# Mixture-of-experts blocks of an audio tower: the order of two VectorE steps, and a TensorE wait split in halves

### What does this kernel compute?

```
buf    = rows of the tokens that chose the expert           # 32 experts, up to 256 rows of 512
gu     = einsum('ech,ehf->ecf', buf, w_gate_up)             # 512 x 512 weights per expert
g, u   = split(gu, 2)
act    = silu(g) * u                                        # 256 wide
y      = einsum('eci,eih->ech', act, w_down)                # 256 x 512 weights per expert
out[t] = sum over the token's experts of weight * y
```

### What was edited?

VectorE takes the low part of the next block's gathered rows before, not after, half 1 of the next gate-up weights' low part. In part 2 of `gate_up`, TensorE waits for the two halves of the low weights one by one (before its first and its third matmul) in place of one wait for both.

```diff
@@ VectorE, expert_step
-                if_real(dve, count, e + 1, lambda b_: (low_gate_up(b_, 1), low_xeT(b_)))
+                if_real(dve, count, e + 1, lambda b_: (low_xeT(b_), low_gate_up(b_, 1)))
@@ VectorE, over_block
                 with dve.If((j + 1).n < count):
+                    low_xeT(b_ + 1)
                     low_gate_up(b_ + 1, 1)
-                    low_xeT(b_ + 1)
@@ TensorE, gate_up
-                        if part == 2 and k == 0:
-                            pe.wait_ge(wgu_lo_ready, b_.n * 2 + 2)
+                        if part == 2 and k % (KD // 2) == 0:
+                            pe.wait_ge(wgu_lo_ready, b_.n * 2 + k // (KD // 2) + 1)
```

### Where does the old version spend its time?

The page is one execution under the profiler, slowest core; times in us unless marked ns, Lnnn a source line. Parts: engine busy times, 40 slices in busy tenths (PEclk is TensorE's granted clock), DMA queues, the critical chain, the costliest instruction groups (busy, mean ns, idle before and its releaser), DMA issues.

```text
span 479.4 us, 7801 instructions
## 1 busy us (share of the span) xinstructions
PE 385.3 (80%) x1820; PEld 288.4 (60%) x1820; DVE 363.7 (76%) x784; ACT 278.3 (58%) x443; POOL 174.4 (36%) x284
## 2 busy tenths in 40 slices
PE   0789959999999999974279999999999999999100
PEld 0554428777777778753157777767677777776000
DVE  1772686799999998867678888888888888888022
ACT  2552013655655564343368888888888888886100
POOL 5100012534444443331264445454554455422200
PEclk9999979999999999977579999999999999999755
DMA  7996104637622111111059999999999999984499
GB/s 233 357 301 250 31 17 160 197 101 204 200 84 81 44 45 46 46 46 55 21 174 290 330 333 340 328 331 345 333 338 371 332 314 348 360 295 50 64 398 356
DMA packets 49528, 102.47 MB, mean 214 GB/s; under 512 B 6635, under 2 KB 7275, under 8 KB 49360
## 3 DMA queue, kind: packets, MB, share of 16 engines
q1 hardware_dynamic: 42604, 90.61, 54.4%
q0 software_dynamic: 6752, 11.15, 11.5%
q10 hardware_dynamic: 132, 0.27, 0.2%
HBM read 88.40 MB, written 19.32 MB: 225 GB/s over the span
## 4 chain that ended last, share of the span: by engine, by line
PE 19%; DVE 15%; issue 6%; DMA 5%; ACT 5%; SPq 1%; ACTq 1%; POOLq 0%; DVEq 0%
PE bank L1591 11%; DVE m_lo L1324 7%; PE bank L1615 6%; ACT w_hi L801 3%; DMA ring<-odd_sums 3%; DVE w_lo L1329 2%; DVE xT_lo L1334 2%; PE bank L1575 2%; DVE xn L1318 1%; ACT xnT L813 1%; DMA sums<-xt,row_idx 1%; DMA small<-token_rows,slot_row 1%; DVE xnT_lo L1339 1%; SPq L478 1%; DVE ring L1388 0%
## 5 line engine op out<-in xcount | busy, mean ns | idle before, releaser
L1324 DVE TENSOR_TENSOR w_lo<-ring,w_hi 128x1024 fp32r<-128x1024 f32 x38 | 46.3, 1219 | 3.3 <-DMA small<-token_rows,slot_row 3.3
L1329 DVE TENSOR_TENSOR w_lo<-ring,w_hi 128x1024 fp32r<-128x1024 f32 x37 | 45.0, 1216 | 0.0
L1324 DVE TENSOR_TENSOR m_lo<-ring,m_hi 128x1024 fp32r<-128x1024 f32 x36 | 43.9, 1218 | 0.0
L801 ACT CAST w_hi<-ring 128x1024 fp32r<-128x1024 f32 x37 | 38.4, 1039 | 0.0
L795 ACT CAST w_hi<-ring 128x1024 fp32r<-128x1024 f32 x38 | 38.1, 1057 | 0.0
L795 ACT CAST m_hi<-ring 128x1024 fp32r<-128x1024 f32 x36 | 36.1, 1056 | 0.2 <-issue 0.2
L1339 DVE TENSOR_TENSOR xnT_lo<-bank,xnT 128x256 fp32r<-128x256 f32 x37 | 15.7, 424 | 26.2 <-ACT xnT L813 25.4
L568 POOL DMA_INDIRECT small<-token_rows,slot_row x24 | 29.6, 1232 | 12.5 <-issue 12.5
L687 ACT ACTIVATE x<-xt,nm_x,rs_x 128x1024 f32<-128x1024 f32 x12 | 14.9, 1241 | 30.4 <-POOL nm_x L541 30.4
L1428 PE MATMUL bank<-w_hi,xT 128*128 128x512 f32 x96 | 28.3, 441 | 1.2 <-ACT xT L655 1.2
L1529 PE MATMUL bank<-ring 128*128 128x512 f32 x64 | 28.2, 594 | 0.0
(11 more groups left out here) (249 smaller groups left out, 1046.6 us busy)
## 6 DMA issues: line engine op xcount, KB each, us to landing
ring<-in_L_ffn_w_gate_up_dram SPq DMA_DIRECT2D x37, 1024.0 KB, 7.8
ring<-in_L_ffn_w_down_dram SPq DMA_DIRECT2D x37, 512.0 KB, 9.2
xt<-in_x_dram SPq DMA_DIRECT2D x51, 64.0 KB
sums<-h SPq DMA_DIRECT2D x12, 256.0 KB, 2.0
odd_sums<-h SPq DMA_DIRECT2D x12, 256.0 KB, 5.9
token_rows<-xf SPq DMA_DIRECT2D x11, 272.0 KB, 2.2
ring<-sums SPq DMA_DIRECT2D x4, 736.0 KB, 8.0
ring<-odd_sums SPq DMA_DIRECT2D x4, 736.0 KB, 9.3
```

The lines of the kernel that those rows point to most:

```text
L801: act_e.copy(wdn_hi[u], wdn[w]).then_inc(wdn_hi_ready, 1)
L1324: dve.tensor_tensor(wgu_lo[u][:, half, :], wgu[w][:, half, :], wgu_hi[u][:, half, :], ALU.subtract).then_inc(wgu_lo_ready, 1)
L1329: dve.tensor_tensor(wdn_lo[u], wdn[w], wdn_hi[u], ALU.subtract).then_inc(wdn_lo_ready, 1)
```

### How fast was the old version?

| | before |
|---|---|
| median of 3 runs | 482.51 us (480.82 to 483.45) |
| profiled execution: time / span | 481.23 us / 479.4 us |
| granted TensorE clock, mean of the span | 0.931 |
| busy: PE, VectorE (DVE), ScalarE (ACT) | 385.3 (80%), 363.7 (76%), 278.3 us (58%) |
| DVE low parts of gate-up weights, L1324 (even, odd), x38 and x36 | 1219 and 1218 ns each |
| DVE low part of gathered rows, L1334, x37 | 682 ns each |
| idle of PE before L1591 (parts of `gate_up`) on `m_hi,xT_lo`, released by DVE L1334 | 4.8 us |
| chain that ended last: PE, DVE, ACT, DMA | 19%, 15%, 5%, 5% |

### Faster or slower?

The edit saved 1.6% of the run time.

The kernel takes 473.97 us (median of 6 runs, 472.92 to 475.5) against 481.41 us (6 runs, 480.72 to 483.45): ratio 0.9841, 95% interval 0.9815 to 0.9866, faster by 1.6%.

The account below looks back on a forecast made before the run. It took the bound to be a ring of waits through VectorE, TensorE and ScalarE, 10.94 us every two blocks, with no engine full; 16 x 0.54 = 8.6 us, taken as 8, gave 474.5 us, range 471.5 to 480.5.

Parts of the forecast that it names:

- The price of the stop: TensorE's wait for the low rows in an odd block's gate-up: 3.42 us against the even block's 2.88, so 0.54 us.
- In an even block it doesn't wait: Gate-up in the expert blocks: TensorE waits for the low rows after part 0 in odd blocks, not in even ones.
- a ring of waits: Expert blocks: waits through VectorE, TensorE and ScalarE close every two blocks, 10.94 us, falling to 10.4 with the change.
- 16 x 0.54 = 8.6 us, taken as 8, and 474.5 us: Sum over the 16 odd expert blocks, each losing its 0.54 us wait; rounded to 8 us, giving 474.5 us.
- its 0.6 us off for a lower clock in the first pairs: First pairs of expert blocks: they run at a lower clock, so 8 us was taken instead of 8.6.
- The over blocks, which "give nothing": Over blocks, outside the 16 odd expert blocks counted: they show no such wait and so add no gain.
- Half 1 of the low weights: VectorE, odd block, after the change: this half ends at about 358.4 us, and part 2 wants it only after 359.
- VectorE's "9.6 us" busy in a pair: VectorE in two expert blocks: its busy 9.6 us stays below the new 10.4 us of a pair.
- The danger, that the weight traffic is at its limit: DMA engines, 339 GB/s: if that is their limit, the four-slot ring runs dry, about 481 us; called the lesser chance.

### Why was the prediction right, and where its reading was too narrow?

The main cause of the 1.6% is TensorE's stop in `gate_up`, once in every two expert blocks, some 0.5 us each time. `gate_up` has three parts: high rows x high weights (part 0), low rows x high weights (part 1), high rows x low weights (part 2). The stop came before part 1. VectorE made the low rows last, behind half 1 of the low weights, though TensorE wanted them first. With the new order on VectorE alone the kernel took 473.4 us, and with TensorE's parts put in VectorE's old order instead, VectorE untouched, 474.51 us; the full change took 473.97 and the kernel before 481.41.

These rows of the kernel before, an odd block and then an even one, are read in the points below. The odd block's part 0 begins at 356.93 us and the next transposes at 360.35, the even block's at 362.32 and 365.20.

```profile
356.17 0.41 DVE L1318 TENSOR_TENSOR xn<-xn,bank 128x256 f32<-128x256 f32 x1
...
356.64 0.44 PE L1600 MATMUL bank<-ident,xn 128*128 128x128 f32 x2 [0.36 <-DVE xn L1318]
...
357.64 0.68 DVE L1334 TENSOR_TENSOR xT_lo<-bank,xT 128x512 fp32r<-128x512 f32 x1
...
358.37 0.77 PEld L1591 LDWEIGHTS bank<-m_hi,xT_lo 128*128 128x128 f32 x4 [0.68 <-DVE xT_lo L1334]
...
360.97 0.42 DVE L1318 TENSOR_TENSOR xn<-xn,bank 128x256 f32<-128x256 f32 x1
...
362.19 0.38 PE L1600 MATMUL bank<-ident,xn 128*128 128x128 f32 x2
...
364.27 1.09 PE L1591 MATMUL bank<-w_lo,xT 128*128 128x512 f32 x4
```

- **The price of the stop, 0.54 us, read as the odd block's 3.42 us less the even block's 2.88, each from the first matmul of `gate_up` to the next transposes.** Right. After the change both take 2.90 us in the stretch read, and the 16 pairs of expert blocks shrank from 173.90 to 165.75 us, 0.51 us a pair. The gap that the trace puts before TensorE's matmul was only 0.25 us; its weight load (the row in which TensorE takes in the matmul's 128x128 operand, here a piece of the low rows) came after 0.68 us of idle time. Where TensorE wasn't stopped, part 1's first weight load began 0.23 us before its first matmul (353.06 and 353.29 us) while part 0 still ran; after the stop both began at 358.37. So the price was read rightly from two like stretches, and the gap alone would have given less than half. The Trainium skill, page "TensorE: Matmul & The Clock Gate", section "Step-by-step: what each phase is for", says that weight loads can be pulled ahead of matmuls in flight; the trace agrees, with those 0.23 us.
- **"In an even block it doesn't wait", taken as a trait of the even blocks.** This step was too narrow, though it cost the forecast nothing, since the change treats both parities. With the new order for odd blocks only, the kernel took 481.78 us and the stop had moved to the even ones (3.8 us of idle TensorE there, 0 in the odd); for even blocks only it took 481.63 us, with the stop in the odd ones (4.6 us). The traces show how the two halves of a pair differ. In the block that stops, TensorE comes to the transposes of the activations before VectorE has silu times up (0.36 us of waiting at 356.64 in the kernel before); from then on it follows VectorE closely, and the low rows come 1.74 us after that product (356.58 to 358.32), later than part 0 ends. In the other block, VectorE had the product ready 0.8 us before TensorE came for it (361.39 and 362.19 us), and so the rows too. That the stop itself sets TensorE back, and so gives VectorE its lead for the next block, fits both runs of one parity; no run lengthened the stop to show it by itself.
- **The gain goes round a ring of waits, through `down`, ScalarE's output and its copy of the activations to VectorE, whose idle time before the low part of the activations takes it up, down to 10.4 us a pair.** The ring is right: a pair takes 165.75 / 16 = 10.36 us, and where the chain that ended last still runs through ScalarE and VectorE, 10.33 us (first matmuls at 347.25 and 357.58 us). VectorE's idle time at that step fell from 25.4 to 16.5 us. That fall is no proof by itself: with the new order for one parity only it fell to 20.6 and 20.7 us, and the time stayed. What the forecast did not have is that in part of the stage TensorE now becomes the limit: 21.99 of 22.00 us busy, at 10.13 us a pair.
- **16 x 0.54 = 8.6 us, taken as 8, and 474.5 us.** The pairs gave 8.15 us and the medians differ by 7.44 us, but that the sum came so near is in part luck. The pairs did not gain alike: one by one they gained between 0.01 and 0.80 us, and eleven of the 16 between 0.52 and 0.80. The two that gained least (0.14 and 0.01 us) end where TensorE now stands before the first matmul of a block, 0.31 us at 326.49 and 0.43 us at 409.16, with no releaser that the profile shows. The kernel before has no such idle time ahead of these two blocks; with VectorE's order alone and with TensorE's part order alone it is there again (0.31 and 0.43, 0.27 and 0.40 us). What it is was not tried. The forecast took its 0.6 us off for a lower clock in the first pairs; only the first pair ran at one (granted clock 0.87 before, 0.85 after), and it gained 0.40 us. And 474.5 was counted from 482.51, the median of three runs; from 481.41, the median of six, the same 8 us would give 473.4.
- **The over blocks, which "give nothing".** In the one profiled pair of executions they took 0.32 us more, and the first block began 0.74 us later. Over seven profiled kernels the over blocks took 22.34 to 22.84 us and the first block began between 242.08 and 244.35 us, so neither can be put down to the change.
- **Half 1 of the low weights, ready at about 358.4, wanted "only after 359".** That time has the stop still in it. By the even block, part 2 begins 1.95 us after part 0 (362.32 and 364.27), so without the stop at 358.88 in the odd one. The conclusion stands with less room: after the change the half was ready at 353.65, and part 2 loaded its first weights at 354.00. (VectorE's "9.6 us" busy in a pair is 9.5 by the row named, 19.19 of 22.00 us over 10.94; nothing hangs on it.)
- **The danger, that the weight traffic is at its limit.** It hardly came to pass: the engines of the DMA moved 342 to 375 GB/s in the stretches of after that were read, against 325 to 369 before. Only once did ScalarE wait for weights, 1.26 us, during the first over block; that block took 6.42 us against 6.04, but 6.21 with the split wait alone, where no such wait stood.
- **The wait for the halves one by one.** The forecast gave it no term of its own, rightly: alone it gave 481.91 us, and without it the new order gave the full gain.

### What carries over to other kernels?

When one engine consumes what another makes, put the two orders side by side and make them the same; either side can be turned, and the cheaper one will do (473.4 us by the producer's order, 474.51 by the consumer's, against 481.41). In a ring with two buffers, a wait seen in every other block need not belong to those blocks: a fix for one parity can move it to the other, so treat both before judging it (481.78 and 481.63 us for one parity, 473.97 for both). Price a stop of TensorE by comparing a block that has it with one that hasn't, from one fixed step to another, and not by the gap before the matmul.

### What was not expected of the hardware?

The issue of weight loads got slower in the kernels whose blocks are faster, without costing much. After the change, late in the expert blocks, the row of the queue's instruction that starts a load of down weights lasts 2.4 to 3.2 us, where it lasted 0.4 to 0.9 us in that stretch before. The timeline of after, SyncE's queue and the one wait that followed:

```profile
402.50 3.15 SPq L422 DMA_DIRECT2D ring<-in_L_ffn_w_down_dram  x1
...
408.11 2.50 SPq L422 DMA_DIRECT2D ring<-in_L_ffn_w_down_dram  x1
...
411.53 2.00 ACT L795 CAST m_hi<-ring 128x1024 fp32r<-128x1024 f32 x2 [1.26 <-DMA ring<-in_L_ffn_w_gate_up_dram]
```

The median time from issue to landing of the gate-up weights rose from 8.0 to 8.6 us between 240 and 430 us, and of the down weights from 9.3 to 10.3. The other two kernels that gained show the same late in the stage: the last three such rows lasted 2.2 to 2.6 us with VectorE's order alone and 2.5 to 2.8 us with TensorE's part order alone, and the medians were 8.7 and 10.3 us in both. In the three that did not gain, the late rows lasted 0.4 to 0.6 us. ScalarE's waits for weights there came to nothing with VectorE's order alone and to 0.2 us with TensorE's part order alone. What holds the queue up was not tried. That the weight traffic would be the next limit if the blocks got faster still is only argued from these rows; it wasn't tried.
